# Three set-up steps turned into stages with dense groups beside them, new interleaving lists, and an attention pass with three buffers

**Profiler page.** One profiled execution on the slowest core, in us unless ns is written; L12 is line 12 of the kernel. 1 busy time (PEld: TensorE's weight loads), 2 busy tenths in 40 slices (PEclk: granted clock), 3 DMA queues, 4 the chain that ended last, 5 costly groups with the idle time before them and its releaser, 6 DMA issues. The chain is left out here.

```text
span 5074.2 us, 70785 instructions
## 1 busy us (share of the span) xinstructions
PE 4047.6 (80%) x21307; PEld 2778.9 (55%) x21307; DVE 3748.5 (74%) x9183; ACT 2851.1 (56%) x7332; POOL 2636.4 (52%) x2517
## 2 busy tenths in 40 slices
PE   2999977888833788985876777799989999967776
PEld 1777755656622466663554444577756666534443
DVE  4666677888931789983679999888878888856665
ACT  1777754665621466662546776788855555434443
POOL 1777777887257233337714444544332223167664
PEclk6999988999966899996978887999999999988887
DMA  1455535644522266652325655566634334422221
GB/s 47 149 154 151 150 88 115 144 136 131 175 76 61 67 168 186 188 162 68 88 79 169 166 166 156 158 184 175 176 113 122 111 113 116 111 80 77 76 74 48
DMA packets 746079, 630.68 MB, mean 124 GB/s; under 512 B 76107, under 2 KB 612003, under 8 KB 745702
## 3 DMA queue, kind: packets, MB, share of 16 engines
q1 hardware_dynamic: 682982, 523.82, 36.1%
q0 software_dynamic: 62720, 102.33, 8.3%
HBM read 362.39 MB, written 265.06 MB: 124 GB/s over the span
## 5 line engine op out<-in xcount | busy, mean ns | idle before, releaser
L1217 POOL DMA_INDIRECT edge_rows<-dram_normed_rows,list_last x588 | 585.0, 995 | 793.8 <-PE banks L1225 521.0
L724 PE MATMUL banks<-centre,line_turned 128*128 128x128 f32 x3136 | 459.4, 294 | 293.1 <-POOL line_turned L802 270.1
L807 DVE TENSOR_REDUCE line_sums<-line_elu 128x4 f32<-128x512 f32 x588 | 396.7, 677 | 334.2 <-ACT line_elu L746 331.2
L724 PEld LDWEIGHTS banks<-centre,line_turned 128*128 128x128 f32 x3136 | 417.0, 205 | 386.8 <-POOL line_turned L802 309.4
L802 POOL TENSOR_TENSOR line_turned<-line_turned,line_elu 128x512 f32<-128x512 f32 x196 | 263.5, 1345 | 578.2 <-DVE line_elu L818 562.3
L758 ACT ACTIVATE line_elu<-banks,gat_bias 128x512 f32<-128x512 f32 x588 | 399.1, 681 | 227.6 <-PE banks L691 222.4
L671 PEld LDWEIGHTS banks<-line_roots,bias_picks 128*128 128x128 f32 x3136 | 417.2, 203 | 147.9 <-ACT line_roots L739 100.8
L671 PE MATMUL banks<-line_roots,bias_picks 128*128 128x128 f32 x3136 | 454.9, 291 | 47.7 <-ACT line_roots L739 41.5
L746 ACT ACTIVATE line_elu<-banks 128x512 f32<-128x512 f32 x392 | 233.0, 594 | 455.4 <-PE banks L724 454.3
L691 PE MATMUL banks<-line_elu,gat_weights 128*128 128x512 f32 x784 | 437.4, 644 | 60.0 <-DVE line_elu L818 47.9
L796 DVE TENSOR_SCALAR line_elu<-line_elu 128x512 f32<-128x512 f32 x588 | 321.1, 549 | 186.5 <-ACT line_elu L758 184.5
(11 more groups left out here) (308 smaller groups left out, 10092.3 us busy)
## 6 DMA issues: line engine op xcount, KB each, us to landing
edge_rows<-dram_normed_rows SPq DMA_DIRECT2D x245, 256.0 KB, 3.5
dram_gat_rows<-gat_rows SPq DMA_DIRECT2D x196, 264.0 KB, 3.4
line_rows<-in_x SPq DMA_DIRECT2D x196, 256.0 KB
dram_normed_rows<-edge_rows SPq DMA_DIRECT2D x196, 256.0 KB, 2.8
out<-line_turned SPq DMA_DIRECT2D x195, 256.0 KB, 2.6
gat_state<-dram_gat_state SPq DMA_DIRECT2D x147, 256.0 KB, 4.2
dram_gat_state<-x_turned SPq DMA_DIRECT2D x98, 256.0 KB
dram_gat_state<-gat_state SPq DMA_DIRECT2D x98, 256.0 KB, 3.0
```

Of the source, the lines that this page charges most:

```text
L724: last = self.nc.tensor.matmul(self.bank(k)[:, self.tile(j)], self.XT[:, k, self.tile(j)], self.w.centre[:, :], start=True, stop=True)
L807: self.nc.vector.tensor_reduce(self.raw[:, k, n, :], tiles_of(self.E[:, k, :]), AX.X, ALU.add).then_inc(self.reduced[n], 1)
L1217: nc.gpsimd.indirect_dma_start(dst[:, j, :], None, table, bass.IndirectOffsetOnAxis(ap=index[:, c * T + j:c * T + j + 1], axis=0)).then_in ...
```

**Old kernel.**

| what | value |
|---|---|
| median of 3 runs | 5080.34 us (5077.7 to 5083.05) |
| the profiled execution's own time | 5076.05 us |
| its span in the profile | 5074.2 us |
| TensorE (PE) busy | 4047.6 us, 80% |
| VectorE (DVE) busy | 3748.5 us, 74% |
| ScalarE (ACT) busy | 2851.1 us, 56% |
| GpSimd (POOL) busy | 2636.4 us, 52% |

**Reference program.**

```python
edge_index = jnp.stack([src, dst])
x = _layernorm(x + _L0_gnn_ref(x, edge_index, W, att_src, att_dst, bias), axis=-1)   # three GAT layers, softmax over the edges of a node, elu
x = _layernorm(x + _L1_gnn_ref(x, src, dst, W, b), axis=-1)                          # mean over the edges of a node, one linear layer
x = _layernorm(x + _L2_gnn_ref(x, weight, self_loop_weight, bias, edge_index, edge_type_8, 100000), axis=-1)  # 8 relations, relu
x = _layernorm(x + _L3_gnn_ref(x, src, dst, Wq, bq, Wk, bk, Wv, bv, Wo, bo), axis=-1)  # attention over the edges of a node
...
# L3: scores = clip(q[dst] . k[src] / 4, -5, 5); ex = exp(scores - max); out = segment_sum(ex / z * v[src]) @ Wo.T + bo
```

**Patch.** Four things change. First, edge_setup, run_masks and segment_counts no longer open blocks of their own: their bodies become lines that run_lines weaves with dense steps, and the dense line is made before them. Their steps and their order stay; their PSUM banks move from 0 to 3 to the EDGE banks.

```diff
@@ edge_setup, run_masks, segment_counts
-    with nc.Block() as block:
-        @block.vector
-        def _(dve):
-            nc.vector.memset(rows[:, :, :], 0.0).then_inc(cleared[0], 1)
...
+    def vector(dve, _):
+        yield
+        nc.vector.memset(rows[:, :, :], 0.0).then_inc(cleared[0], 1)
+        nc.vector.memset(ones[:, :], 1.0).then_inc(step[0], 1)
+        yield
+        dve.wait_ge(step[0], step.at(0, 0, 0))
...
+    run_lines(nc, beside, 1, vector=vector, sync=sync, tensor=tensor)
@@ edge_passes
-    with ExitStack() as tmp:
-        edge_setup(nc, a, w, e, ps, sig, sig.buffers(tmp))
-    with ExitStack() as tmp:
-        run_masks(nc, w, e, ps, sig, sig.buffers(tmp))
-    with ExitStack() as tmp:
-        segment_counts(nc, w, e, ps, sig, sig.buffers(tmp))
     line = DenseLine(nc, a, w, ps, sig, sb, out)
...
     beside = Beside(line)
+    with ExitStack() as tmp:
+        edge_setup(nc, a, w, e, ps, sig, sig.buffers(tmp), beside)
+    with ExitStack() as tmp:
+        run_masks(nc, w, e, ps, sig, sig.buffers(tmp), beside)
+    with ExitStack() as tmp:
+        segment_counts(nc, w, e, ps, sig, sig.buffers(tmp), beside)
```

Third, the attention pass keeps three chunks in its buffers instead of two (its PSUM output banks stay two), and every wait for the chunk before last becomes one for the chunk three back:

```diff
+DEEP = 3
...
-    Y, R = take(2, T, D), take(4, T, D)
-    F, Q, G, K, X, V, S, Z, N0, O = (take(2, ROWS) for _ in range(10))
-    link = sb("att_link", [P, 2, ROWS], BF16)
+    Y, R = take(DEEP, T, D), take(4, T, D)
+    F, Q, G, K, X, V, S, Z, N0, O = (take(DEEP, ROWS) for _ in range(10))
+    link = sb("att_link", [P, DEEP, ROWS], BF16)
...
-        i, u = q % 2, q // 2
+        i, u = q % DEEP, q // DEEP
...
-        bank = ps[:, OUT + i, :]
-        if u:
+        bank = ps[:, OUT + q % 2, :]
+        if q >= 2:
             pe.wait_ge(norm.normed[0], norm.normed.at(0, q - 2))
```

Fourth, the normalisation of a chunk waits for the chunk before it ahead of its statistics and no longer ahead of its shift:

```diff
     def stats_of(self, dve, c, s, rows):
+        if c:
+            dve.wait_ge(self.normed[0], self.normed.at(0, c - 1, s))
...
     def shift_of(self, dve, c, s, mask=None):
         dve.wait_ge(self.powered[0], self.powered.at(0, c, s))
-        if c:
-            dve.wait_ge(self.normed[0], self.normed.at(0, c - 1, s))
```

More of the change, by code:

```diff
@@ L69 @@
[L69 to L72, removed]
+            "AAAAAAAAA",
     },
@@ L112 @@
+        "scalar":
+            "aaaabaabbbbacabd",
         "gpsimd":
[L113 to L116, removed]
+            "b",
@@ L123 @@
[L123 to L126, removed]
+            "AbAbAaAbAcAacddacbaA",
+    },
+    {
+        "sync":
+            "faAbAABgBBCchCCDdDiDEEjeEFfFFGkGGHgHHlIIhImJJJiKnKKLjoLLMkMMpNNlNOqOOPmrPPQnQQsRRoRStSSTpaTTAqAABbBB"
+            "CcrCCDsDdDEtEEeFFFaGfGGHbgHHIIcIhJJJdKiKKLejLLMMfMkNNNgOlOOPhmPPQQiQnRRRjSoSSTkpTTAAlAqBBBmCrCCDnsDD"
+            "EEoEtFFFpGaGGHqbHHIIrI",
+        "tensor":
+            "ebbcAdcAcfcedcAceAcfBcdeBcdBfdBdeCfdeCdegdCeCgfeDehDfegDefDfegEffEhfgEfiEfghgFgFjhgFgiFgGgiGghiGhjGh"
+            "khHhHhjiHhiHhijhIikIiiIjilIikjiJjkJjJjlJjkKlkKjmjkljKkmKkLklLkmlnkLlkLlmMnlMloMMlnmlNmlNmnompNmNmOnm"
+            "oOmnnomOnpOnPnoPnpoqnPonPopQqoQorQQoqopRopRpqrpRspRpqSprqSpqspSqrSqqTstqTqTqTsrtaArArtrAsrArsstBrsaB"
+            "rsBrsBtasbCstCstCatCtcDtbDtaDtaDtbacabEaaEEcdEabaFbcFabdbFbFbcGbdcGbcedbGceGcHcdHcedfcHdcHdIefIdgIdI"
+            "fdedJefJdegeJeJefKegfKefhgeKfhKfLfgLfhgifLgfLgMhiMgjMgMighgNhiNghjhNhNhiOhjiOhikjhOikOiPijPikjliPjiP"
+            "jQklQjmQjQljkjRklRjkmkRkRklSkmlSklnmkSlnSlTlmTlnmolTmlTmAnoAmpAmAomnmBnoBmnpnBnBnoCnpoCnoqpnCoqCoDop"
+            "DoqproDpoDpEqrEpsEpErpqpFqrFpqsqFqFqrGqsrGqrtsqGrtGrHrsHrtsarHsrHsItaIsbIsIt",
+        "scalar":
+            "ababbcbAcbAAcedccedfAceAAcfBdeBBcdBcdfBBcdeCcdeCCfedCgdCCedegdDfDeDfegDfDDhfefgEefEEefhEegEEfgfgFhfF"
+            "FgigfhFgiFFgGjiGGghgGhigGGhjghHhHHhjiHhkiHHijhIiihIIkhiIhiIIjkjiJjkJJijlJijlJJikKjklKKjmkljKkkjKKmLj"
+            "klLLjklmLlkLLnklMlkmMMknMlMMlnomNmlNNmlnolmNmlNNmOmnoOOnpnomOnnmOOpPmnoPPmnopPonPPqnoQonpQQnqQoQQoqr"
+            "pRopRoRpqorpRpoRRpqSpqrsSSqspSqqpSSrpqTpqTsTTqTTtqsrtqArqAArtrArsAAsarstBrssaBBBrBBrstsrtCraCCstCast"
+            "CCtsbDstbDDtaDacDDtbatcaatEbtEEEacEEabdFbcFFabdabFbaFFabcGbcdGGcedbGccbGGeHbcdHHbcdeHdcHHfcIdecIIdfI"
+            "cIIdfdegJefJJdegdeJedJJdefKefgKKfhgeKffeKKhLefgLLefghLgfLLifMghfMMgiMfMMgighjNhiNNghjghNhgNNghiOhijO"
+            "OikjhOiihOOkPhijPPhijkPjiPPliQjkiQQjlQiQQjljkmRklRRjkmjkRkjRRjklSklmSSlnmkSllkSSnTklmTTklmnTmlTTolAm"
+            "nlAAmoAlAAmomnpBnoBBmnpmnBnmBBmnoCnopCCoqpnCoonCCqDnopDDnopqDpoDDroEpqoEEprEoEEprpqsFqrFFpqspqFqpFFp"
+            "qrGqrsGGrtsqGrrqGGtHqrsHHqrstHsrHHarIstrIIsaIrIIs",
+        "gpsimd":
+            "AcdABBCeCDfDEEgFFGGhHHiIIjJJKkKLlLMMNmNOnOPoPQQRpRSqSTTArAsBBtCCDDaEEFbFGcGHdHIIJeJKfKLgLMMNhNOiOPjP"
+            "QQRkRSlSTmTAABnBCoCDpDEEFqFGrGHsHIIzztzz",
+        "vector":
+            "cdadbabbcbbdeeceeAffceeccffBdcecdffddCdggdefggeDeggfeehhfegEffhhffhghiiFgiighgiigGjjghjjihHjjhhikhkh"
+            "IijkkikkiillJjiklljlljjKmkmjljmkmkLkkmmlknnMnnlmllnonlolNmnoomoommOpnpmompnpnPnnpponqqQqoqpooqqorroR"
+            "pqrrpssppSqrprpsqsqTqsrsqttqttsArttararsBrtrsraasaasCstsbbatDtbbtcctabbtccEbaccaddaaFbacddbddbbGeceb"
+            "dbececHceecffdcIffedffdggddJedfggeggeeKhfhegehfhfLfhhfiigfMiihgiigjjggNhgijjhjjhhOkikhjhkikiPikkillj"
+            "iQllkjlljmmjjRkjlmmkmmkkSnlnkmknlnlTlnnloomlAoonmoomppmmBnmoppnppnnCqoqnpnqoqoDoqqorrpoErrqprrpssppF"
+            "qprssqssqqGtrtqsqtrtrHrttraasrI",
+    },
@@ new lines @@
+    {
+        "sync":
+            "cAAAAAAAsdteafbAAg",
+        "tensor":
+            "satsbAAAAstaAAbAtttbactataatbaaAbcAdaaabbdbbAeAcdbebcbAAcfcccccdefccecdfdedfdAd",
+        "scalar":
+            "tsbatbAAAAAAAstabsttsstabtaaaatbctctaatabbdabbdaaAbcedbecbbbcbccccfdcecfecdfcdedcfdcde",
+        "gpsimd":
+            "zzzzzzzzzzzzazzzzbzzzzzzzzzzzzzzzzzzzzzzzzzzzzzzzzzzzczzzzzzzzzzzdzzezzzzz",
+        "vector":
+            "AtsaabbsaabsbstsabbtAAtAtaAtAtaAbAaAAaAaAaAcAcbddAcAcbAcbcAbAbAcbAdAdeecddeefcfeecdffcecfA",
+    },
@@ L130 @@
         "tensor":
-            "att",
+            "jlk",
         "scalar":
-            "tbta",
+            "il",
         "vector":
@@ new lines @@
+            "LdLMdedgLdMMNhMNNOefeNeOeOhPfeegOePPeQefPfiQQfRfffQRffRSfigRjSSgTgggSgTgTjAhgTgAgAhBkhAhBBkhChihBhCC"
+            "hhDihjCliDiDiEiliiDEijEiFiEmFFjGjkjjFjGGjHmkjGjHjHInkHkknkIIlkkJmknIkJkJlKoJllKKolLlmnllKLlLlMlmLmpM"
+            "MmNmmmMNmmNOmpnNnOqOPnnOnPnPQqonnPnoQrQRoQoorRoRpSooqrRoSSoTpoSsppTTpApqppTspApABpqAqtBBqCqrqqBCCtDq"
+            "qrCrqDDEaDrrEarErFsrtErFrFsGbsFsGGbsHstsGsHHssIsttHcIIttattIcbtat",
+        "scalar":
+            "tsatatbttAatatabAbBctAtAAcABtCabaBbBtbBCBDabbCaCCdCDEadbDaDDEDFcEEeEFEGbecFbFFFGbHGcGGGfHIcfcdcHcHHI"
+            "HJcdcIIIIJKcedJcJJJKcLddKdcKKdKLdMdgeLgLdLLMdNdMdMMMNOefNeNNehNOehePfOegOeOPOQePfePPePefQfRffQfQfQiR"
+            "QSfigRfRRfRfSgTggSgSgjSTSgAjghTTgTgThAgBgAhAAkhBhAChihBkBhBhCBDihjChChChiCiiDEliilDiDijDEDFiEiEEiiEF"
+            "jGjkjFjFjFmGFjHmjkGGjGHjGIjjHkHknkHnHkkIlkJmkInIkIkIJlkKJkJlJolJlKLolmlnKlKlKLKMlLmlLLlLlmMmNmmMmMmM"
+            "pNMOmpNnNmNmNOmPnnnOnOOqPOnQnoqPPnPnoPnQnRQoQoroQrQoRoSpqrRoRoRSRTpoSoSopSopSpTAsppqTTpTpsTABpqApAAp"
+            "ApqBqCqqrBBtBqCBqDtrCCqCqCDqEqDrDrDarDrEarFsrEtErErEsFrGrFsFFbsGsFHstsGbGsGsHGIstHsHHsHstItttacItIIt"
+            "bIa",
@@ L263 @@
+            "TAqTqTTAqTpTABTApqArAApABApBApqBpCBrBBCrBCBqCBDrCsCCqDCCDqCDqEDqDDqrDEDEFDsEttErEEFsFErEsrEFrGsFrsFF"
+            "rGFGFsGFHtGtGGHtHGsGHGItsHaHHsHIHsIHstIsaIbIIabtIIaIbbt",
     },
@@ L1000, in dense_weights, with edge_setup @@
     sig.end(1)
-def edge_setup(nc, a, w, e, ps, sig, sb):
+def edge_setup(nc, a, w, e, ps, sig, sb, beside):
     NB, NTP, NT = e.blocks, e.padded, e.tiles
     BIG = float(1 << 21)
+    spread = ps[:, EDGE[0]:EDGE[2], :].rearrange("p b (f n) -> p (b f) n", n=ROWS // 2)
+    assert NTP <= ROWS // 2
     idx = sb("edge_fields", [P, NB, 4, P], I32)
@@ new lines, in gpsimd @@
+    def gpsimd(pool, _):
+        yield
+        nc.gpsimd.memset(fill[:, :], -1).then_inc(padded[0], 1)
+        nc.gpsimd.memset(idx[:, :, 0, :], 0)
+        nc.gpsimd.memset(idx[:, :, 1, :], e.n_nodes)
+        nc.gpsimd.memset(idx[:, :, 2, :], e.n_nodes + 1)
+        nc.gpsimd.memset(idx[:, :, 3, :], 0).then_inc(padded[0], 1)
+        nc.gpsimd.iota(w.slot_i[:, :], pattern=[[P, NT]], base=0, channel_multiplier=1).then_inc(numbered[0], 1)
+        yield
+        pool.wait_ge(numbered[0], numbered.at(0, 0))
@@ new lines, in sync @@
+    def sync(sp, _):
+        yield
+        sp.wait_ge(padded[0], padded.at(0, 0, 1))
+        for dst, src in srcs:
+            sp.dma_start(dst, src).then_inc(loaded[0], 16)
+        sp.dma_start(w.pos_dram[0:whole * P, :].rearrange("(p n) b -> p (n b)", p=P),
+                     fill[:, 0:whole]).then_inc(filled[0], 16)
+        rest = e.n_nodes - whole * P
+        if rest:
+            sp.dma_start(w.pos_dram[whole * P:e.n_nodes, :], fill[0:rest, 0:1]).then_inc(filled[0], 16)
+        yield
+        sp.wait_ge(compared[0], compared.at(0, 0))
```

(183 more changed lines are left out.)

550 lines of the change are left out of this document (188 added, 362 removed).

**Predicted.** It took VectorE to bound stages with dense groups beside edge work, GpSimd the gather stages, and a chain of waits attention. Sum: 5080 - 220 + 35 + 10 - 35 = 4870 us, range 4785 to 4955.

**After the run.** Faster: a run takes 4.5% less time than it did.

| | before | after |
|---|---|---|
| median | 5079.02 us | 4854.80 us (4 runs, 4834.33 to 4855.82) |
| ratio | | 0.9548 (95% interval 0.9522 to 0.9574) |
| span of the profiled execution | 5074.2 us | 4853.5 us |

What follows compares the result with a forecast made beforehand.

Steps and rivals of the forecast that it cites:

- Where the gather stages have room: Gather stages: GpSimd bounds them at about 1.27 us an issue, some 250 us for 196, while TensorE has idle time.
- The cost of filling them: Gather stages: one GpSimd addition of about 1.3 us a group plus in-order waits, +35 us for 22 groups more.
- the rival: Gather stages: dense additions waiting for VectorE hold gathers, +300 us instead of +35, kernel near 5135 us; chance of slower 0.04.
- What leaves the busy stages: Busy stages: 24.5 dense groups leave at an estimated 9 us each, removing 220 us.
- That the busy stages are bound by VectorE: Stages with dense groups beside edge work: an engine bounds; VectorE busy 47.29 of 50 us before the first row gathers.
- Set-up: Set-up stages: dense steps put beside them, set-up work interleaved with VectorE's small chain, +10 us.
- Attention: Attention pass: a chain of waits, 49 chunks in about 590 us; three buffers save 0.7 us a chunk, -35 us.

**Why the prediction was right in the direction and nearly in the sum, and where its terms were off.**

The main cause, outright: dense work left the busy stages for stages that left TensorE and VectorE idle, above all the two in which GpSimd gathers rows. The busy stages other than attention hold 24.5 dense groups fewer and took 194.5 us less; the two gather stages took 22 of those groups for 34.3 us more, and the stretch ahead of the first stage 2.5 for 11.8 us more. That nets 148 us. That the room under the gathers is real is shown by taking it away: with the 44.5 groups that now stand beside the gathers run behind them, nothing else changed, the kernel took 5306.0 us (one run) instead of 4854.8 us, 451 us more, 10 us a group. Placement alone is not the whole of it: with only eight groups moved under the gathers in the kernel before, and the order of what stayed kept, the kernel gained 18 us, 2.3 us a group. So the new order of the lists has a part in the 148 us, and how they divide between placement and order was not measured. The second, separate cause is the attention pass, 72 us: with its two buffers and old lists put back the kernel took 4929.3 us. The prediction was 4870 us, by four terms: the gather stages, the busy stages, the set-up and attention.

- Where the gather stages have room. The prediction read that GpSimd bounds them at about 1.27 us an issue, 250 us for 196, and that the other engines were idle. A gather alone took 255.4 us. This step held.
- The cost of filling them. It gave 35 us to the two stages; they grew by 21.6 and 12.7 us, 34.3 together. This held as well, and the rival, that dense additions waiting for VectorE hold the gathers behind them, did not happen: GpSimd waited 1.2 us for VectorE in the first gather stage and 2.4 us in the second.
- What leaves the busy stages. It gave 24.5 groups at 9 us, 220 us. Measured are 194.5 us over all busy stages other than attention, 7.9 us a group. The step that failed is that each step taken out is worth the same everywhere. The softmax and sums stages lost 21.9 groups and 188.9 us, 8.6 us a group; first rows, sage and the relation pass lost 2.5 groups net and 5.6 us, 2.2 us a group, and sage lost 1.5 groups and no time at all, though TensorE was busy 95% of it; what bounds sage is not shown. The estimate of 9 us was that of VectorE's work, with TensorE put at about the same; run by themselves, 22 groups kept VectorE busy 8.3 us and TensorE 10.6 us each.
- That the busy stages are bound by VectorE. It is so in the sums of layer 1: VectorE busy 94% of the stage in both kernels, its work down by 65 us, the stage by 72 us. It is not so in the sums of layer 0, where GpSimd also does position lookups. In the first 450 us of that stage before, GpSimd's 361.4 us of work and 88 us between its issues fill the whole stretch; VectorE bounds the tail behind the last lookup, which the new order does away with. GpSimd's waits in the stage, the kernel before:

```profile
POOL line_turned L802 <- DVE line_elu L818: 76.5, 10, 12.4
...
POOL gat_own L1815 <- DMA gat_own<-dram_gat_own_rows: 29.0, 6, 9.4
```

and after:

```profile
POOL line_turned L837 <- DVE line_elu L853: 1.0, 1, 1.0
POOL gat_own L1882 <- DMA gat_own<-dram_gat_own_rows: 0.4, 1, 0.4
```

These waits of 105.5 us look like the loss, and they are not: 99.7 us of them fall behind 1283.50 us, when the last lookup was done and GpSimd had little left to do. In those last 136.0 us VectorE was busy 125.4 us (the window 1283.50:1419.49 of the kernel before), and 14 of the 49 edge chunks stand behind the last lookup in GpSimd's list. After, the lists spread the chunks over all lookups: the last lookup starts at 1322.10 us, 9 us before the stage ends. GpSimd's work and the time between its issues come to 430.2 + 56.4 + 39.6 + 6.6 = 533 us of 538.9: GpSimd bounds the whole stage, and it even does 22 lookups more in it. VectorE's 458.2 us of work fit under that. So this stage gained its 75 us by fewer steps and by an order without the tail, together. Two runs on the kernel before show that fewer steps alone do not give it: with eight groups' steps moved out of this stage and the order of the rest kept, it lost 32.6 us; with the remaining dense steps spread over the stage by rough durations but the 14 chunks left behind the last lookup, it grew by 23.3 us over before, though VectorE's work was that of the other run, 477.1 against 478.8 us. How the 75 us part between the two was not separated further.

- Set-up. It gave 10 us for 2.5 groups beside it; the stretch ahead of first rows grew by 11.8 us, and first rows, with 3.7 groups fewer, fell by 17.2 us. This held.
- Attention. It gave 35 us, 0.7 us a chunk, and named GpSimd's eight issues a chunk, 10.2 us, as the next bound. That the pass is a chain of waits and what bounds it next were right, the size was off: the pass took 609.4 us, not about 590, lost 72 us, 1.5 us a chunk, and reached that bound. GpSimd's 401.2 us of work and 112 us between issues are 513 of 537 us. The prediction put the gain down to three buffers and did not name the lists. By the runs a buffer alone gives nothing: three buffers with the old lists took 4928.1 us, the same as two, and VectorE still waited 152.5 us for the projection; with the new lists, which by the code need the third buffer, it waited 39.0 us.

Two terms off in opposite directions, 25 us too much for the busy stages and 37 us too little for attention, left the sum 15 us from the time. That it came so close is luck: neither error was foreseen, and they happened to cancel.

The Trainium skill, page "Perfetto Trace Analysis", section "Optimization Strategy", says that where the most-contended engine changes over time, performance may improve by interleaving the regimes. The trace agrees: GpSimd's regime of 255.4 us and the dense regime of 263.4 us ran in 286.7 us when interleaved. The same section says that the same gap repeating on the engine that should be saturated can mean too few buffers for the next tile. Here a gap of up to 5.2 us repeated on VectorE in 49 chunks, and a third buffer without a new order left it at 152.5 us in all. So here the measurement bears the sentence out only in part: the buffer was needed for the new order, and without that order it gave nothing.

**What to carry to other kernels.**

Look for stages in which one engine alone works and ask what independent work may move there: the work costs there only what it adds to that engine, 1.5 us a group, against the 8.6 us a group that the softmax and sums stages lost. Price what it leaves stage by stage, and do not go by a busy share alone: the sums of layer 1, VectorE busy 94%, gave 10 us a group, and sage, TensorE busy 95%, gave nothing for 1.5 groups. Look also at what is left where the steps stood: in the sums of layer 0, eight groups' steps taken out near the end, with the edge chunks left there, gave 4 us a group. A long wait on an engine is no loss if nothing of value stands behind it: cut the stage at the last piece of work that matters and see on which side the wait falls. When engines work strictly in list order, a step placed too early blocks all behind it, so a deeper buffer pays only together with an order that uses it, and an order is worth measuring like any other change.

**What was not expected of the hardware.**

The dense groups alone, four in flight, took 12 us each though TensorE was busy only 10.6 us and VectorE 8.3 us a group (232.97 and 183.55 us by 22); under the gathers, at 13 us a group, they lost almost nothing. TensorE's granted clock was 0.50 to 0.51 in the gathers with nothing for it to do, 0.65 in the first gather stage before and 0.96 in it after, so the filled stage ran near the upper of its two levels (2.4 GHz) and the empty one at the lower (1.2 GHz).

The sums stage of layer 0 with the same steps took 580.9 us in one order and 636.9 us in another, VectorE busy 478.8 and 477.1 us.
